# Maxima of the next sequence between the FFN products, turns written out, and one activation pass with a split on VectorE

**Profiler page.** How to read it: one execution, slowest core, us unless ns; L and a number is a source line. 1 busy time by engine, 2 the same in 40 slices (tenths; PEclk the granted TensorE clock), 3 DMA queues, 4 the chain that set the end, 5 groups by cost and what they waited for, 6 DMA issues and landing times. The chain is left out here.

```text
span 6077.4 us, 134960 instructions
## 1 busy us (share of the span) xinstructions
PE 5438.5 (89%) x44572; PEld 4765.4 (78%) x44572; DVE 3324.8 (55%) x7521; ACT 3370.0 (55%) x6461; POOL 524.1 (9%) x588
## 2 busy tenths in 40 slices
PE   5999999999999999999999996889988998899888
PEld 4887787877787778778778875788888888788877
DVE  5555555555555555555555554555555555555554
ACT  2555555555555545555555552666666666666665
POOL 0000000000000000000000000111111111111111
PEclk7999999999999999999999996999999999999999
DMA  3443443443344344334434432222222222222221
GB/s 65 68 59 56 67 59 60 63 64 59 59 68 59 57 66 59 61 62 61 63 58 68 59 53 58 49 48 51 52 54 48 51 51 52 51 51 52 55 48 37
DMA packets 448904, 346.27 MB, mean 57 GB/s; under 512 B 164528, under 2 KB 447568, under 8 KB 448592
## 3 DMA queue, kind: packets, MB, share of 16 engines
q1 hardware_dynamic: 448592, 341.30, 33.1%
HBM read 59.00 MB, written 33.55 MB: 15 GB/s over the span
## 5 line engine op out<-in xcount | busy, mean ns | idle before, releaser
L811 DVE TENSOR_REDUCE L_neg<-L_ring 128x4 f32<-128x480 f32 (+2 forms) x1792 | 1109.8, 667 | 207.0 <-PE L_ring L984 124.2
L650 ACT ACTIVATE L_probs<-L_ring 120x512 f32<-120x512 f32 (+1 forms) x1792 | 969.7, 598 | 331.8 <-PE L_ring L1016 143.8
L629 ACT ACTIVATE L_qs<-L_ring 8x1024 fp32r<-8x1024 f32 x384 | 387.9, 1016 | 1072.3 <-PE L_ring L998 1068.3
L788 DVE TENSOR_TENSOR L_big_lo<-L_split,L_big_hi 128x512 fp32r<-128x512 f32 x512 | 360.0, 703 | 555.0 <-ACT L_split L612 552.5
L1013 PE MATMUL L_ring<-L_qs,L_ks 104*120 104x256 f32 (+1 forms) x3072 | 641.9, 310 | 7.6 <-DVE L_neg L811 1.8
L604 ACT ACTIVATE L_big_hi<-L_ring,L_b 128x256 fp32r<-128x256 f32 x1024 | 429.4, 470 | 353.1 <-PE L_ring L894 347.0
L894 PE MATMUL L_ring<-L_ht_hi,L_w_hi 128*128 128x256 f32 x2048 | 597.2, 292 | 3.5 <-DVEq L62 2.0
L894 PE MATMUL L_acc<-L_w_hi,L_big_hi 128*128 128x256 f32 x2048 | 587.4, 287 | 2.6 <-DVE L_big_lo L788 2.6
L894 PE MATMUL L_acc<-L_w_hi,L_big_lo 128*128 128x256 f32 x2048 | 577.3, 282 | 0.0
L894 PE MATMUL L_acc<-L_w_lo,L_big_hi 128*128 128x256 f32 x2048 | 577.1, 282 | 0.0
L894 PE MATMUL L_ring<-L_ht_hi,L_w_lo 128*128 128x256 f32 x2048 | 575.2, 281 | 0.0
(11 more groups left out here) (198 smaller groups left out, 13093.4 us busy)
## 6 DMA issues: line engine op xcount, KB each, us to landing
L_qs<-L_probs SPq DMA_DIRECT2D x1152, 128.0 KB, 4.1
L_ks<-L_probs SPq DMA_DIRECT2D x384, 128.0 KB, 4.9
L_ks<-L_probs SPq DMA_DIRECT2D x768, 60.0 KB, 2.6
L_xin<-in_x SPq DMA_DIRECT2D x64, 256.0 KB, 3.5
middle<-L_x SPq DMA_DIRECT2D x64, 256.0 KB, 3.6
L_xin<-middle SPq DMA_DIRECT2D x64, 256.0 KB, 3.0
out<-L_x SPq DMA_DIRECT2D x64, 256.0 KB, 2.2
L_cin<-in_ctx SPq DMA_DIRECT2D x128, 120.0 KB, 2.8
```

What stands on the lines that cost most here:

```text
L629: act.activation(v.qs[rows, :, :].rearrange("p (r t) n -> p t r n", t=KT)[:, what[2], :, :], bank_of(v, what)[rows, 0:SEQ].rearrange("p (a ...
L650: act.activation(probs_of(v, (a, g))[0:rows, 512 * n:512 * n + 512], bank_of(v, (*what, n))[0:rows, :], ACT.Exp, scale=DK ** -0.5).then_in ...
L788: last = dve.tensor_tensor(lo, v.full, hi.bitcast(F32), ALU.subtract)
L811: dve.tensor_reduce(out, scores, AX.X, ALU.max, negate=True).then_inc(v.maxed.sem, 1)
```

**Timings so far.**

| | before |
|---|---|
| median of 3, us | 6081.95 (6080.97 to 6085.71) |
| profiled execution, us | 6079.21 |
| its span, us | 6077.4 |
| TensorE (PE) busy, us | 5438.5 (89%) |
| VectorE (DVE) busy, us | 3324.8 (55%) |
| ScalarE (ACT) busy, us | 3370.0 (55%) |
| GpSimd (POOL) busy, us | 524.1 (9%) |
| mean granted TensorE clock | 0.945 |
| DMA | 346.27 MB, mean 57 GB/s |

**Computes.**

```python
def mha(q_in, k_in, v_in, wq, wk, wv, wo, causal):
    q, k, v = split_heads(q_in @ wq), split_heads(k_in @ wk), split_heads(v_in @ wv)
    attn = einsum("bhqd,bhkd->bhqk", q, k) * DK ** -0.5
    if causal: attn = where(tril, attn, -inf)
    return merge_heads(softmax(attn) @ v) @ wo
# layer 0
h = layer_norm(x, ln1);  x = x + mha(h, h, h, sa, causal=True)
h = layer_norm(x, ln2);  x = x + mha(h, ctx, ctx, ca, causal=False)
h = layer_norm(x, ln3);  x = x + (relu(h @ ffn_w1 + b1) @ ffn_w2 + b2)
# layer 1
q = layer_norm(x, qn) @ q_w;  k, v = split(layer_norm(ctx, cn) @ kv_w)
x = x + softmax(where(mask, -max, q k^T * scale)) v @ proj_w + proj_b
h = layer_norm(x, n2);  x = x + gelu(h @ fc1_w + fc1_b, exact) @ fc2_w + fc2_b
```

**Patch.** Three things are changed. The maxima of the first half of the heads and their turn (`early`) leave phase 1 and are put between the last FFN products of phase 2, one sequence ahead; in layer 1 the norm `n2` and the first two up products go from phase 2 to phase 1; `RUNS` is another list for both layers. The hardware loop becomes a Python loop, so all 31 turns stand in the program one after the other, with constant wait values. The activation of an up product is done once by ScalarE, into `full`; VectorE copies it to the high part (rounded to fp32r), waits for that, and subtracts.

```diff
 RUNS = [
-    [0, 1, 1, 4, 4, 1, 3, 2, 2, 1, 1, 1, 3, 1, 2, 1, 4, 1, 1, 1, 3, 1, 1, 2, 2, 1, 3, 3, 5, 2, 1, 2, 4, 1, 1,
-     2, 1, 1, 1, 1, 1, 1, 1, 1, 2, 2, 3, 2, 2, 2, 2],
-    [0, 1, 1, 3, 1, 1, 1, 2, 2, 1, 1, 1, 1, 2, 1, 1, 3, 1, 5, 1, 5, 2, 1, 1, 1, 1, 7, 1, 1, 2, 1, 1, 1, 3],
+    [1, 1, 1, 2, 3, 3, 1, 1, 2, 1, 2, 2, 3, 3, 8, 1, 4, 1, 2, 1, 1, 2, 4, 1, 3, 4, 4, 2, 2, 2, 4, 1, 5, 1, 3,
+     1, 2, 1, 6],
+    [0, 2, 1, 1, 1, 1, 1, 2, 1, 1, 4, 2, 1, 1, 1, 3, 3, 3, 1, 1, 3, 1, 1, 2, 1, 1, 3, 1, 4, 3, 2, 2, 1, 2],
 ]
...
     def value(self, factor, constant):
-        if isinstance(self.turn, int):
-            assert self.turn * factor + constant > 0
-            return self.turn * factor + constant
-        base = self.bases[factor]
-        self.n = (self.n + 1) % len(self.scratch)
-        self.engine.reg_add(self.scratch[self.n], base, constant)
-        return self.scratch[self.n]
+        assert self.turn * factor + constant > 0
+        return self.turn * factor + constant
...
+    a = attentions[0]
+    early = [("max", a, 0, n) for n in range(max_jobs(a))] + [("c", a, 0)]
+    late = [step for step in attention(a) if step not in early]
+
+    def woven(blocks, between):
+        out, at = [], 0
+        for i, block in enumerate(blocks):
+            upto = (i + 1) * len(between) // len(blocks)
+            out += block + between[at:upto]
+            at = upto
+        return out
+
     if first:
...
-        phase1 = attention("sa") + k_ca + output("sa")[:-1] + v_ca + output("sa")[-1:] + normalise("ln2") + q_ca
+        phase1 = late + k_ca + output("sa")[:-1] + v_ca + output("sa")[-1:] + normalise("ln2") + q_ca
...
-            normalise("ln3") + [("bias", "ln3")] + up[0] + up[1] + down[0] + up[2] + down[1] + up[3] + down[2] + down[3]
+            normalise("ln3") + [("bias", "ln3")] + \
+            woven([up[0], up[1], down[0], up[2], down[1], up[3], down[2], down[3]], early)
     else:
...
-        phase1 = attention("ca") + output("ca")
-        phase2 = [("prefetch",)] + next_context + normalise("n2") + [("bias", "n2"), ("mask",)] + next_qkv[:2] + \
-            next_x[:2] + up[0] + up[1] + next_x[2:] + down[0] + next_qkv[2:4] + [("bias", "qn")] + next_qkv[4:] + \
-            up[2] + down[1] + up[3] + down[2] + down[3]
-    prepare = next_norm + next_qkv + ([] if first else [("mask",), ("bias", "qn")])
+        phase1 = late + output("ca") + normalise("n2") + [("bias", "n2")] + up[0] + up[1]
+        phase2 = [("prefetch",)] + next_context + [("mask",)] + next_x[:2] + next_qkv[:2] + next_x[2:] + down[0] + \
+            next_qkv[2:4] + [("bias", "qn")] + next_qkv[4:] + woven([up[2], down[1], up[3], down[2], down[3]], early)
+    prepare = next_norm + next_qkv + early + ([] if first else [("mask",), ("bias", "qn")])
...
-                with engine.Fori(0, PER_SLOT - 1) as turn:
-                    counts = Counts(engine, turn, scratch)
-                    counts.bases = bases
-                    for k, register in bases.items():
-                        engine.reg_mov(register, turn * k)
-                    for ahead, what in both:
-                        step(0 if ahead else 1, Seq(counts), what)
-                    for ahead, what in both:
-                        step(1 if ahead else 0, Seq(counts, 0 if ahead else 1), what)
+            for turn in range(PER_SLOT - 1):
+                counts = Counts(engine, turn)
+                for ahead, what in both:
+                    step(0 if ahead else 1, Seq(counts), what)
+                for ahead, what in both:
+                    step(1 if ahead else 0, Seq(counts, 0 if ahead else 1), what)
...
                 if what[0] == "split" and what[1] == "up":
-                    hi, _, width = split_to(v, what[1:])
-                    bank, half = bank_of(v, what[1:]), width // 2
+                    bank, half = bank_of(v, what[1:]), SEQ
                     act.wait_ge(v.ring_ready.sem, v.ring_ready.value(seq, what[1:]))
-                    for m in range(2):
-                        at, column = slice(m * half, (m + 1) * half), 2 * what[2] + m
-                        act.activation(hi[:, at], bank[:, at], ACT.Relu if first else ACT.Gelu,
-                                       bias=b1[:, column:column + 1])
-
                     before, back = ring_before(up_jobs.index(what[1:]), len(up_jobs), FRING)
...
                         if job[0] == "up":
+                            dve.tensor_copy(hi, v.full).then_inc(v.hi_ready.sem, 1)
+                            dve.wait_ge(v.hi_ready.sem, v.hi_ready.value(seq, job))
                             last = dve.tensor_tensor(lo, v.full, hi.bitcast(F32), ALU.subtract)
```

More of the change, by code:

```diff
@@ L96, with __init__ @@
 class Counts:
-    def __init__(self, engine, turn, scratch):
-        self.engine, self.turn, self.scratch, self.bases, self.n = engine, turn, scratch, {}, 0
+    def __init__(self, engine, turn):
+        self.engine, self.turn = engine, turn
     def value(self, factor, constant):
-        if isinstance(self.turn, int):
-            assert self.turn * factor + constant > 0
-            return self.turn * factor + constant
-        base = self.bases[factor]
-        self.n = (self.n + 1) % len(self.scratch)
-        self.engine.reg_add(self.scratch[self.n], base, constant)
-        return self.scratch[self.n]
+        assert self.turn * factor + constant > 0
+        return self.turn * factor + constant
 class Seq:
@@ L130, in begun @@
     def begun(self, back):
-        return not isinstance(self.counts.turn, int) or self.counts.turn + self.ahead - back >= -1
+        return self.counts.turn + self.ahead - back >= -1
 class Slot:
@@ L268, in layer @@
         pads_set = semaphore("pads_set")
-        slots, multiples = [], set()
+        slots = []
         for s in range(SLOTS):
@@ L307, in signal @@
             def signal(name, engine, events, step=1):
-                multiples.add(len(events) * step)
                 made = Signal(semaphore(f"{name}{s}"), events, step)
@@ L330, in layer @@
             v.lo_ready = signal("lo_ready", "dve", split_events(split_jobs))
+            v.hi_ready = signal("hi_ready", "dve", [(("split", *job), job) for job in up_jobs])
             v.rden_ready = signal("rden_ready", "dve", events("turned"))
@@ L410, in in_both_slots @@
                         if pass_by:
-                            pass_by(s, Seq(Counts(engine, 0, None), -1), what)
+                            pass_by(s, Seq(Counts(engine, 0), -1), what)
                         continue
-                    step(s, Seq(Counts(engine, 0, None), -1), what)
+                    step(s, Seq(Counts(engine, 0), -1), what)
                     for made in slots[s].signals[name]:
@@ L418, in in_both_slots @@
             for what in phase1:
[L419 to L422, removed]
-                with engine.Fori(0, PER_SLOT - 1) as turn:
-                    counts = Counts(engine, turn, scratch)
-                    counts.bases = bases
-                    for k, register in bases.items():
-                        engine.reg_mov(register, turn * k)
-                    for ahead, what in both:
-                        step(0 if ahead else 1, Seq(counts), what)
-                    for ahead, what in both:
-                        step(1 if ahead else 0, Seq(counts, 0 if ahead else 1), what)
-            last = Seq(Counts(engine, PER_SLOT - 1, None))
+                step(0, Seq(Counts(engine, 0)), what)
+            for turn in range(PER_SLOT - 1):
[4 more added lines that the diff above has]
+                    step(1 if ahead else 0, Seq(counts, 0 if ahead else 1), what)
+            last = Seq(Counts(engine, PER_SLOT - 1))
             ending = [(0 if ahead else 1, what) for ahead, what in both] + [(1, what) for what in phase2]
@@ L502, in load @@
                 token, row = seq.place(s) * SEQ, seq.place(s) * CTX
-                if free:
-                    token, row = sp.snap(token), sp.snap(row)
                 for done, value in free:
@@ L546, in step @@
                 elif what == ("down", 3):
-                    token = sp.snap(seq.place(s) * SEQ)
+                    token = seq.place(s) * SEQ
                     sp.wait_ge(v.x_ready.sem, v.x_ready.value(seq, "ffn"))
@@ L552, in _ @@
             for s in range(SLOTS):
-                load(s, Seq(Counts(sp, 0, None)))
+                load(s, Seq(Counts(sp, 0)))
             in_both_slots(sp, "sp", step)
@@ L646, in step @@
                     before, back = ring_before(groups.index((a, g)), len(groups), PRING)
-                    act.wait_ge(v.probs_used.sem, v.probs_used.value(seq, groups[before], back))
+                    group = groups[before]
+                    back -= turns_ago(("scores", *group), ("weighted", *group))
+                    act.wait_ge(v.probs_used.sem, v.probs_used.value(seq, group, back))
                     for n in range(score_jobs(a)):
@@ L652, in step @@
                 elif what[0] == "heads":
```

(13 more changed lines are left out.)

**After the run.** Change in run time: -5.8%.

| | before | after |
|---|---|---|
| median, us | 6083.74 (6080.97 to 6085.71) | 5731.12 (5725.04 to 5734.21) |
| profiled execution, its span, us | 6079.21, 6077.4 | 5734.21, 5732.4 |
| TensorE busy, us | 5438.5 (89%) | 5259.1 (92%) |
| VectorE, ScalarE busy, us | 3324.8, 3370.0 | 3599.9, 2854.3 |
| mean granted TensorE clock | 0.945 | 0.970 |

The ratio is 0.9419, 95% interval 0.9403 to 0.9436: 352.6 us less, where 212 us were forecast. The medians are of four timed executions each. Layer 0, with the set-up of layer 1, ends at 3,733 us in the kernel before, and not at about 3,850 us.

The account below looks back on a forecast made before the run. The prediction took TensorE to bound both layers. Its terms, 88 + 15 + 50 + 55 = 208 us, taken from 6082 us gave about 5870 us, range 5770 to 6000 us.

Parts of the forecast that it names:

- The bound, and where a gain can lie: Both layers: TensorE bounds, busy 5438.5 of 6077.4 us; only its 639 us idle and its stream's pace can change.
- forecast at 88 + 15 = 103 us: Loop returns: all 88 us of layer 0's "issue" waits go, and 15 us are counted for layer 1's returns.
- forecast at 50 + 55 = 105 us: Waits: 50 of 100.6 us for c's last reduction, 55 of 208 us for a norm and the attention output.
- guesses on two others: Waits on a norm's result (110.9 us) and the attention output's low part (97.2 us): 55 us taken off both together.
- forecast as nearly nothing directly: Up products' activation: product to low part goes from 2.60 to 2.36 us, bank free after 0.96 instead of 1.90 us.
- Code loading as the risk: Straight code's instruction stream falls behind where all engines are refilled; part of the 0.08 chance for slower.
- The time given for it, about 6150 us: Slower case, fetching or copies delaying maxima: 3 us more in each of 62 turns beyond what is saved; slower 0.08.

**Why the prediction was wrong: the gain was forecast from the idle time, the path was VectorE's row maxima and TensorE's clock.**

The main cause: in the old order the row maxima of both slots stood together at the start of each half turn. In layer 0 ten reductions in a row took VectorE 5.93 us, one every 0.59 us (each is recorded as 0.67 us in the mean; in a row they overlap a little), while the pair of products that feeds one starts every 0.35 us at full clock, so that VectorE bound this stretch: busy for 4.00 of 4 us, with 16 products of TensorE, where its pace would have allowed some 23. TensorE, short of work, was then granted half clock in many of the halves (44 of 61 with the turns written out), and longer where the loop's return lay just before (at half clock a pair starts every 0.64 us, so that both engines bound the stretch about equally). The new order puts a part of these reductions between FFN products, where TensorE has enough of its own. With nothing changed but the turns written out and the reductions halved, layer 0 of the old order took 3467 us, as short as the changed kernel's 3472 us; with whole reductions it took 3628 us. Both the bound and the clock count. Halving the reductions took the mean half of layer 0 from 54.6 to 52.0 us and its lost clock from 1.6 to 0.2 us. The halves that kept full clock in these two runs lasted 53.7 and 51.8 us, so an estimate from them gives 1.9 us a half to the bound itself and 0.7 us to the clock.

This is layer 0, where 261 of the 345 us were gained. The whole kernels took nearly the same time as well, 5738 us with halved reductions in the old order and 5731 us changed, but in layer 1 by other means: there the maxima bind in the new order as well (halving them took 78 us more), and of the changes the single activation pass was worth most, 85 us.

Step by step:

1. **The bound, and where a gain can lie.** The prediction said that the change can act on the 639 us of TensorE's idle time and on the pace of its stream, but gave the pace no term in its sum. This step failed. Only 165.6 us of the gain are idle time; 179.4 us are busy time with the same products. The lost clock (time multiplied by 1 - granted clock) fell from 334 to 172 us, and in layer 0 the granted clock went from 0.95 to 1.00. Spacing counts too: a product of 256 columns is busy for 0.28 us, but in a full stream the next starts 0.12 us later, so that products that are spaced out add up to more busy time. The Trainium skill, "Trainium Kernel Development and Optimization", section "Performance Expectations", calls matmul busy time a bad measure of the distance to the roofline, because matmuls are pipelined. This trace agrees that busy time misleads, with 44572 products in 5438.5 us and in 5259.1 us of it, though here most of the difference has the size of the lost clock.

2. **The written-out turns, forecast at 88 + 15 = 103 us.** Alone on the old kernel they gave 84 us. In the profiled execution, the slowest of its four and 65 us shorter than the one before, layer 0 gained 105 us and layer 1 lost 39 us: 14 of 61 halves of layer 1 ran 10 us at half clock and lasted 38.7 instead of 35.3 us. Why the clock falls there stays open. The size was about right, for the order of before, as a sum of two misses: layer 0 gained more than its 88 us, and layer 1's 15 us were a loss. But the worth of a return depends on what stands behind it: with the loop put back into the changed kernel, the time rose by 252 us. There a return costs 8.5 us in layer 0, 4.6 us idle and 3.9 us in the stretch at half clock behind it, in which TensorE had work all the time. In the old order a return cost 4.2 us, 2.9 us idle and 1.3 us behind it: the maxima bound that stretch anyway, and part of the low clock was hidden. The loop and the old order hid one another: new order and split with the loop gave 102 us, the written-out turns alone 84 us, both together 353 us.

3. **The new order, forecast at 50 + 55 = 105 us.** This is the term that was mis-sized most. With the turns already written out, the new order alone was worth 6002 - 5795 = 207 us; by layers, in the profiled executions, 170 us in layer 0 and 39 us in layer 1. The prediction read it from the waits of the turning of the maxima (`c`) for the last of them (100.6 us) and from guesses on two others. That line counts only the last reduction of a row of them; of the earlier ones 33.8 and 10.6 us show in two smaller lines, and the rest as TensorE products that are spaced out, not as idle time. It left out the clock as well. The sign that was there to be read is VectorE's busy time by stretch: 55% in the whole span, 100% in the 4 us after a change of slots, together with the few products of TensorE there. In layer 1 the new order also halves ScalarE's table loads (253 to 128 in both layers, 1.28 us each; with the activations put back to two passes they are 128 too, so this comes from the order). No run separates what they are worth.

4. **The activation in one pass, forecast as nearly nothing directly.** It is worth 63 us in the medians, and by layers of the profiled executions 85 us in layer 1, less 15 us in layer 0, where the down products wait 22.1 us for the low parts that the added copy delays, against 0.8 us with two passes. The share of busy time (55% for both engines) hid this as well. In layer 1 the two passes bring back a wait of 35 us for the bank of the turned maxima (`c`), which ScalarE empties, and 1.3 us of lost clock per half turn, close to the 1.4 us by which the half is longer. The halves that kept full clock differ by only 0.4 us (33.7 and 33.3 us), so some 1 us of the 1.4 us is an estimate of the clock's share. That the passes stand ahead of this move in ScalarE's queue is an argument from the order of the program; no run moved them there.

5. **Code loading as the risk.** It did not come: 7.15 MB over the two instruction queues instead of 4.97 MB, at 0.6% of the DMA engines, and no wait of TensorE inside the turns is ended by "issue". The time given for it, about 6150 us, also does not follow from its terms: 62 x 3 = 186 us beyond what is saved is 6082 + 186, about 6270 us, and on top of the forecast it is 5870 + 186, about 6060 us.

The three parts, taken one after the other, are 84 + 207 + 63 = 354 us. That this is the 353 us measured is no check, as each step starts where the last one ended; in another sequence the parts have other sizes. That the weaving itself matters, and not only that the maxima are a sequence ahead, is supported by a run with the early maxima in one lump behind the last product: 371 us more, all of it in layer 0, with a granted clock of 0.93 from 200 to 3400 us. That run shifts other steps as well, so its size belongs to both.

On the clock, the Trainium skill, "TensorE: Matmul & The Clock Gate", section "HAM oscillation — how this bites in real kernels", tells of a kernel that falls back to the half clock after a wait and pays for it in every iteration. The trace agrees: in the kernel before, behind each of the loop's returns in layer 0 the granted clock was 0.50 for 7 to 10 us, and with the turns written out in the new order it was 1.00 from 200 to 3400 us.

**What to carry to other kernels.**

Look at the busy time of the other engines in stretches of a few microseconds at the places where slots or phases change, not in shares of the span: an engine at 55% of the whole can bound such a stretch, and the bound shows there as few products of TensorE per stretch, often not as idle time. The full share alone does not say it: in the changed kernel VectorE is busy for 4.0 of 4 us in the same place, but TensorE runs 26 products there, and 41 in the 4 us behind them. Count a gap in TensorE's work together with the low clock behind it, and ask which engine would bound that stretch: if another one does, the low clock is hidden, and a change that frees that engine makes the gap dearer. So price parts that touch the same stretch together: here the parts gave 84 us and 102 us apart and 353 us together.

**What was not expected of the hardware.**

- Halving what a VectorE reduction reads (480 to 240 elements per partition in the commonest form) took its mean from 0.666 to 0.413 us. The Trainium skill, "VectorE: DVE Perf Modes", section "🎯 Rules for kernel authors", calls `tensor_reduce` the slowest operation of the engine on a hot path; the trace bears on this only so far that it is VectorE's costliest group here, 1114.2 us of 3599.9 us.
- A loop's return left TensorE idle for 2.9 us in one order of the work and for 4.6 us in the other. Why it is longer there was not tried.
- In layer 1 the same returns cost almost nothing: with the loop put back its time was 2255 us against 2260 us, and the old order even got 39 us longer without them. The record shows the clock in it: with the loop the halves alternate between 33.3 us with no lost clock and 34.9 us with 1.7 us of it, and without it 39 of 61 halves lose 1.7 us. What decides in which half the clock falls stays open.
